# Cross-attention and feed-forward kernel: row scores in tiles of 128 rows, maxima issued by ACT, squares added by VectorE, a later split, and an earlier first projection

**Trace summary.** How to read it: one execution, slowest core, us unless ns; L and a number is a source line. 1 busy time by engine, 2 the same in 40 slices (tenths; PEclk the granted TensorE clock), 3 DMA queues, 4 the chain that set the end, 5 groups by cost and what they waited for, 6 DMA issues and landing times.

```text
span 409.2 us, 5481 instructions
## 1 busy us (share of the span) xinstructions
PE 377.0 (92%) x1942; PEld 193.5 (47%) x1962; DVE 309.4 (76%) x583; ACT 171.6 (42%) x312; POOL 64.0 (16%) x68
## 2 busy tenths in 40 slices
PE   8699999999989999998899999969999789599996
PEld 3446454646364646453344555545444333344342
DVE  1855878688878888856997789989849889799601
ACT  1213135554455545532554455556433552444200
POOL 4300000101010101010121033324222322300000
PEclk9789999999999999998999999999999899699999
DMA  8833862517575752120084000000000000001101
GB/s 238 297 105 74 158 191 79 172 32 169 138 160 152 175 140 74 53 75 2 1 127 80 2 1 2 1 1 2 0 2 0 0 0 2 1 0 54 51 26 53
DMA packets 27144, 29.53 MB, mean 72 GB/s; under 512 B 2598, under 2 KB 22214, under 8 KB 27116
## 3 DMA queue, kind: packets, MB, share of 16 engines
q1 hardware_dynamic: 22512, 22.64, 18.4%
q0 software_dynamic: 4176, 6.29, 9.0%
q10 hardware_dynamic: 428, 0.24, 0.3%
HBM read 23.42 MB, written 1.84 MB: 62 GB/s over the span
## 4 chain that ended last, share of the span: by engine, by line
PE 50%; DVE 21%; issue 8%; DMA 7%; SPq 7%; ACT 5%; POOL 1%; POOLq 0%; ACTq 0%; DVEq 0%
PE bank L1025 12%; PE bank L847 6%; PE bank L919 6%; PE bank L1065 5%; DMA kq_st<-max_sb 4%; PE bank L878 4%; PE bank L812 4%; DVE wqo L745 4%; PE bank L859 3%; PE bank L880 3%; SPq L239 3%; DVE row_max L569 3%; SPq L245 3%; DVE w_hat L624 2%; DVE ec_sb L751 2%
## 5 line engine op out<-in xcount | busy, mean ns | idle before, releaser
L1025 PE MATMUL bank<-q_part,w_sb 128*128 128x384 f16 (+1 forms) x512 | 101.9, 357 | 4.3 <-DVE w_sb L628 3.2
L569 DVE TENSOR_REDUCE row_max<-bank 112x1 f32<-112x375 f32 x128 | 65.3, 543 | 30.8 <-PE bank L859 30.3
L1025 PEld LDWEIGHTS bank<-q_part,w_sb 128*128 128x128 bf16 x512 | 50.1, 99 | 54.5 <-issue 3.6
L425 ACT ACTIVATE ec_sb<-bank 125x448 f32<-125x448 f32 x96 | 50.4, 546 | 45.0 <-PE bank L880 45.0
L353 POOL TENSOR_TENSOR ssq<-ssq,sq_sb 128x384 f32<-128x384 f32 (+1 forms) x30 | 35.8, 1192 | 58.6 <-ACT sq_sb L494 58.2
L878 PE MATMUL bank<-kq_st 98*125 98x448 bf16 x96 | 35.8, 373 | 7.2 <-DMA kq_st<-max_sb 5.2
L859 PE MATMUL bank<-kq_st 106*112 106x375 bf16 x128 | 35.7, 327 | 2.0 <-DVE row_max L569 1.2
L438 ACT ACTIVATE w_scale<-bank 128x512 bf16<-128x512 f32 x48 | 26.3, 595 | 25.9 <-remote 16.6
L880 PE MATMUL bank<-kq_st 106*125 106x448 bf16 x96 | 34.3, 357 | 0.0
L327 POOL TENSOR_TENSOR xo_t<-xo_t,q_rest 128x448 f32<-128x448 f32 x8 | 9.3, 1166 | 142.0 <-DVE q_rest L598 142.0
L847 PE MATMUL bank<-xo_t,wqo 128*128 128x448 f32 x64 | 28.6, 584 | 0.8 <-ACT xo_t L397 0.8
(11 more groups left out here) (90 smaller groups left out, 497.2 us busy)
## 6 DMA issues: line engine op xcount, KB each, us to landing
ec_sb<-ctx_t SPq DMA_DIRECT2D x8, 750.0 KB, 6.9
kq_st<-q_part SPq DMA_DIRECT2D x48, 112.0 KB, 3.1
kq_st<-k_part SPq DMA_DIRECT2D x48, 93.8 KB, 2.8
w_sb<-w_gu POOLq DMA_DIRECT2D x4, 1024.0 KB, 10.9
w_sb<-w_proj POOLq DMA_DIRECT2D x1, 2048.0 KB, 15.6
x_sb<-x SPq DMA_DIRECT2D x7, 256.0 KB, 7.7
out<-wqo SPq DMA_DIRECT2D x7, 256.0 KB, 2.0
wqo<-wq SPq DMA_DIRECT2D x1, 1024.0 KB, 9.8
```

The lines of the kernel that those rows point to most:

```text
L425: act.activation(e_v[:, c, g, :], bank[SC[u % 2]][0:KC, 0:RS], ACT.Exp).then_inc(exp_done, 1)
L569: dve.tensor_reduce(row_max[:, h:h + 1], bank[MX[h % 3]][0:S, 0:NKEY], AX_X, ALU.max).then_inc(mx_read, 1)
L1025: last = pe.matmul(bank[to][:, 0:width], w_gu_v[:, j // JM, c, col:col + P], x2t[:, half, c, first:first + width], start=(c == 0 and half ...
```

**Timings so far.**

| what | before |
|---|---|
| median of 3 runs | 410.54 us (408.95 to 411.13) |
| the profiled execution | 411.02 us, span 409.2 us |
| busy: PE, VectorE, ACT, GpSimd | 377.0, 309.4, 171.6, 64.0 us |
| attention, 55 to 197 us: PE busy, VectorE busy | 133.9, 111.5 of 142 us |
| feed-forward, 262 to 302 us: PE, VectorE | 36.0, 33.3 of 40 us |
| row scores (L859), 128 matmuls | 35.7 us busy, 327 ns each; 0.16 us each on the chain of waits |
| row maxima (L569), 128 reductions | 65.3 us busy, 543 ns |
| matmuls of 32 columns (L893), 192 | 563 ns each, 23.6 us busy |
| adds of squares (L353), GpSimd, 15 of 384 and 15 of 512 | 1119 and 1265 ns |
| VectorE in the attention, 98 to 200 us: w_hat L624, w_scale L606, w_sign L616 | 681, 411, 679 ns |
| the same, 218 to 350 us | 1092, 758, 926 ns (14, 13, 13 of them) |
| VectorE's f16 split (L751), 384 and 512 elements | 0.55 us undisturbed (733 ns mean to 350 us) and 682 ns |

**Computes.**

```python
# x: 8 x 112 x 512, context: 8 x 375 x 512, f32; 16 query heads of 32 in 4 groups, 4 key/value heads
Q = (layernorm(x) @ Wq) / sqrt(32);  K = ctx @ Wk;  V = ctx @ Wv
scores = einsum('bqghd,bkgd->bghqk', Q, K) + slope * (key - query)
w = softmax(where(mask, scores, neg))                  # row maximum is subtracted
x = x + einsum('bghqk,bkgd->bqghd', w, V).reshape(8, 112, 512) @ Wo

g, u = split(layernorm(x) @ ternary_quant(w_gate_up).T)  # 2 x 2048 hidden units
h = silu(g) * u
hn = h * rsqrt(mean(h * h, axis=-1) + eps)             # RMS norm over 2048
x = x + hn @ ternary_quant(w_proj).T
# ternary_quant: bf16, groups of 64: scale = mean|w|, then round(w / scale) to -1, 0, 1, times scale
```

**Change tried.** Row scores are computed in 7 x 2 tiles of 128 rows instead of 16 heads of 112. A tile that straddles two key groups takes two matmuls of 64 rows. The maxima's DMA is issued by ACT at the end of its block instead of by SP. The adds of squares go from GpSimd to VectorE, one block behind the product. ACT's f16 split of part 0 comes one block later and stands ahead of the square. The first projection waits for the second last product instead of the last one.

```diff
@@ -82,13 +82,15 @@
 BIG = 3.3895313892515355e38
 XROWS = 10
 KB_ROWS = 96 + XROWS
-MROWS = 2 * H
+
+NX = HS // P
+MROWS = 2 * NX
 KA_ROWS = 96 + 2
 A_, B_ = 0, 1
 
 K_STRIPS = {B_: (0, 0, 1), A_: (1, 2, 0)}
 Q_STRIPS = {B_: (0, 1, 0), A_: (1, 0, 2)}
-assert NT * P == TOK and NC * KC == NKEY and GU_CH == 4 * KD and sum(PART_TOK) == TOK
+assert NX * P == HS and NT * P == TOK and NC * KC == NKEY and GU_CH == 4 * KD and sum(PART_TOK) == TOK
 
 
 def layer(nc, x, ctx_t, mask, wq, wk, wv, wo, w_gu, w_proj, k_rows, q_rows, ident, group_mean, out):
...
@@ -249,10 +251,6 @@
                 sp.dma_start(k_st[96:97, b % 2, B_, :, :].rearrange("p g n -> p (g n)"),
                              mask_less[b:G * B:B, 0:NKEY]).then_inc(kb_in[b % 2], 16)
 
-            def max_to_rows(b):
-                sp.wait_ge(max_copied, b + 1)
-                sp.dma_start(q_st[96:KA_ROWS, b % 2, A_, :], max_sb[:, :]).then_inc(max_in[b % 2], 16)
-
             sp.dma_start(wk_sb[:, :, :], wk.rearrange("(c p) n -> p c n", p=P)).then_inc(wk_in, 16)
             load_ctx(0)
             load_x(0)
...
@@ -343,30 +339,15 @@
                     load_gate_up(b)
                 if b == 6:
                     pool.dma_start(w_pr_v[:, :, :], w_proj.rearrange("(c p) n -> p c n", p=P)).then_inc(w_in[KD], 16)
-            def add_square(part, j):
-
-                n = 16 * part + j
-                to = ssq[:, 0:PART_TOK[0]] if part == 0 else ssq[:, PART_TOK[0]:TOK]
-                pool.wait_ge(sq_done, n + 1)
-                if part or j > 1:
-                    pool.wait_ge(acc_done, 15 * part + j - 1)
-                pool.tensor_tensor(to, to, sq_sb[:, j % 2, 0:PART_TOK[part]], ALU.add).then_inc(acc_done, 1)
-
             def invert_rms(part):
                 tiles = len(PART_TILES[part])
                 pool.wait_ge(mean_sq, part + 1)
                 pool.tensor_tensor(rms[:, part, 0:tiles], rms[:, part, 0:tiles], half_pow[:, 0:tiles], ALU.pow) \
                     .then_inc(rms_done, 1)
 
-            for j in range(NJ):
-                if j in WO_AT:
-                    invert_deviation(WO_AT[j])
-                if j > 1:
-                    add_square(0, j - 1)
-            add_square(0, NJ - 1)
+            for n in sorted(WO_AT):
+                invert_deviation(WO_AT[n])
             invert_rms(0)
-            for j in range(1, NJ):
-                add_square(1, j)
             invert_rms(1)
 
         @block.scalar
@@ -384,6 +365,10 @@
                 act.activation(v_sb[0:KC, b % 2, :, :],
                                bank[from_bank][0:KC, 0:NC * G * DH].rearrange("p (c n) -> p c n", c=NC),
                                ACT.Copy).then_inc(v_copied, 1)
+
+            def max_to_rows(b):
+                act.wait_ge(max_copied, b + 1)
+                act.dma_start(q_st[96:KA_ROWS, b % 2, A_, :], max_sb[:, :]).then_inc(max_in[b % 2], 16)
 
             def k_high(b):
                 act.wait_ge(kt_done, b + 1)
@@ -415,6 +400,8 @@
             for t in range(4, NT):
                 copy_xt(t)
             for n in range(R, 2 * R):
+                if n == 6:
+                    max_to_rows(0)
                 scale_q(n)
 
             def exp(b, u):
@@ -464,6 +451,8 @@
                         x2_high(u // 4)
                     if b == 7 and u == 4:
                         copy_means(10)
+                if b + 1 < B:
+                    max_to_rows(b + 1)
                 if b in END_MEANS:
                     copy_means(END_MEANS[b])
                 copy_sums(b)
@@ -502,6 +491,8 @@
             for n in range(2 * NJ):
                 part, j = n // NJ, n % NJ
                 gate(part, j)
+                if n > NJ + 4:
+                    hid_high(0, n - NJ - 5)
                 if n > 0:
                     square((n - 1) // NJ, (n - 1) % NJ)
                 if n in TURN_AT:
@@ -510,10 +501,8 @@
                     copy_means(MEANS_AT[n])
                 if n + 1 in MEANS_AT:
                     double_abs(MEANS_AT[n + 1])
-                if n > NJ + 3:
-                    hid_high(0, n - NJ - 4)
             square(1, NJ - 1)
-            for j in range(NJ - 4, NJ):
+            for j in range(NJ - 5, NJ):
                 hid_high(0, j)
             for j in range(NJ):
                 hid_high(1, j)
@@ -564,12 +553,12 @@
                     dve.tensor_tensor(k_part[:, s, 2, :], k_rest[:, :], k_part[:, s, 1, :], ALU.subtract) \
                         .then_inc(k_split, 1)
 
-            def read_max(b, h):
-                dve.wait_ge(mx_done, H * b + h + 1)
-                dve.tensor_reduce(row_max[:, h:h + 1], bank[MX[h % 3]][0:S, 0:NKEY], AX_X, ALU.max).then_inc(mx_read, 1)
+            def read_max(b, i):
+                dve.wait_ge(mx_done, NX * b + i + 1)
+                dve.tensor_reduce(row_max[:, i:i + 1], bank[MX[i % 3]][:, 0:NKEY], AX_X, ALU.max).then_inc(mx_read, 1)
 
             def split_max(b):
-                dve.wait_ge(mx_read, H * (b + 1))
+                dve.wait_ge(mx_read, NX * (b + 1))
                 if b > 0:
                     dve.wait_ge(mt_done, b)
                 dve.tensor_scalar(neg_max[:, 0, :], row_max[:, :], -1.0, None, ALU.mult).then_inc(max_h, 1)
...
@@ -721,6 +710,15 @@
                 dve.scalar_tensor_tensor(out=hidden[part][:, j, :], in0=bank[2 + j % 2][:, 0:width], scalar=DOWN,
                                          in1=silu[:, j % 2, 0:width], op0=ALU.mult, op1=ALU.mult).then_inc(h_done, 1)
 
+            def add_square(part, j):
+
+                n = 16 * part + j
+                to = ssq[:, 0:PART_TOK[0]] if part == 0 else ssq[:, PART_TOK[0]:TOK]
+                dve.wait_ge(sq_done, n + 1)
+                if part or j > 1:
+                    dve.wait_ge(acc_done, 15 * part + j - 1)
+                dve.tensor_tensor(to, to, sq_sb[:, j % 2, 0:PART_TOK[part]], ALU.add).then_inc(acc_done, 1)
+
             def mean_square(part):
                 tiles = len(PART_TILES[part])
                 dve.wait_ge(sum_done, part + 1)
@@ -776,12 +774,15 @@
                     quantize(*HALF_AT[n])
                 if n in WO_AT:
                     add_attention(WO_AT[n])
+                if (n - 1) % NJ > 0 and n > 1:
+                    add_square((n - 1) // NJ, (n - 1) % NJ)
                 if n == NJ + 1:
                     mean_square(0)
                 if n == NJ + 2:
                     diagonals(0)
                 if n > NJ + 3:
                     split_step(0, n - NJ - 4)
+            add_square(1, NJ - 1)
             for j in range(NJ - 4, NJ + 1):
                 split_step(0, j)
                 if j == NJ - 3:
@@ -849,15 +850,21 @@
                 if chunks[-1] == KD - 1:
                     last.then_inc(q_done, 1)
 
-            def row_scores(b, h):
-                if h > 2:
-                    pe.wait_ge(mx_read, H * b + h - 2)
+            def row_scores(b, i):
+                if i > 2:
+                    pe.wait_ge(mx_read, NX * b + i - 2)
                 elif b > 0:
-                    pe.wait_ge(mx_read, H * b)
-                    if MX[h] == MT:
+                    pe.wait_ge(mx_read, NX * b)
+                    if MX[i] == MT:
                         pe.wait_ge(max_copied, b)
-                pe.matmul(bank[MX[h % 3]][0:S, 0:NKEY], q_st[0:KB_ROWS, b % 2, B_, h * S:(h + 1) * S],
-                          k_st[0:KB_ROWS, b % 2, B_, h // R, :], start=True, stop=True).then_inc(mx_done, 1)
+                at = 0
+                while at < P:
+                    g = (i * P + at) // RS
+                    to = min(P, (g + 1) * RS - i * P)
+                    last = pe.matmul(bank[MX[i % 3]][at:to, 0:NKEY], q_st[0:KB_ROWS, b % 2, B_, i * P + at:i * P + to],
+                                     k_st[0:KB_ROWS, b % 2, B_, g, :], start=True, stop=True)
+                    at = to
+                last.then_inc(mx_done, 1)
 
             def stacked(b):
                 pe.wait_ge(qb_in[b % 2], 48 * uses(b))
@@ -867,7 +874,7 @@
                 pe.wait_ge(max_split, b + 1)
                 if b > 0:
                     pe.wait_ge(max_copied, b)
-                pe.transpose(max_t, neg_max[:, :, :].rearrange("p a h -> p (a h)"), id16[0:S, 0:S]).then_inc(mt_done, 1)
+                pe.transpose(max_t, neg_max[:, :, :].rearrange("p a i -> p (a i)"), id16[:, :]).then_inc(mt_done, 1)
 
             def scores(b, u):
                 s, c, g = b % 2, u // G, u % G
...
@@ -980,8 +987,8 @@
                         if u == 1:
                             stacked(b + 1)
                         if u > 0:
-                            for h in range(H * (u - 1) // 11, H * u // 11):
-                                row_scores(b + 1, h)
+                            for i in range(NX * (u - 1) // 11, NX * u // 11):
+                                row_scores(b + 1, i)
                     if u == 3 and b + 2 < B:
                         keys(b + 2)
                     if u == 6:
...
@@ -1050,7 +1057,10 @@
```

(38 more changed lines are left out.)

**Predicted.** Bounds: PE, nearly without slack but for the maxima's copy, in attention; VectorE and its round trip with ACT in the feed-forward's second half. Terms of -5, -2, -4.5, -1 and -2.5 sum to -15, taken as 12.5: 398 us, range 393 to 404.

**Outcome.** The kernel now needs 5.1% less time.

The changed kernel takes 388.42 us (median of 4 runs, 387.24 to 388.53), the kernel before 409.75 us (406.31 to 411.13) beside it: a ratio of 0.9485, 95% interval 0.9421 to 0.9549. The profiled execution took 387.24 us, with a span of 385.3 us.

What follows compares the result with a forecast made beforehand.

Steps and rivals of the forecast that it cites:

- The maxima's DMA: Attention blocks: issued by ACT about 2 us sooner, it lands before PE's first scores need it, saving 5 us.
- Row scores in tiles of 128 rows: Attention blocks: paired 64-row matmuls overlap and cost about one, saving two matmuls a block over eight blocks, 2 us.
- That VectorE's reductions are off the attention's path: Attention blocks: VectorE's two reductions fewer a block, 8.7 us in all, are mostly off the path.
- That GpSimd's add is what stretches a VectorE operation: Feed-forward: a 1.26 us GpSimd add stretches the VectorE operation beside it; roughly 20 us of stretching goes, 18 of adds come.
- The second half: Feed-forward's second half, paced by VectorE and its round trip with ACT: unstretched operations and the later split save 4.5 us.
- the pair of quantising blocks: Feed-forward's second half: a pair of blocks in which VectorE quantises weights falls from 10.6 to about 9.2 us.
- the floor: Feed-forward's second half: PE's 41.8 us of work in that 48 us stretch is the next limit.
- The stretch before it: Feed-forward stretch ahead of the second half: the same move of adds and later split save 1 us.
- The hand-over: Between feed-forward and part 1's scaling: earlier projection and a prompt last add bring the sum of squares forward, saving 2.5 us.
- The 2.5 us taken off: Whole kernel: the 15 us sum of terms is cut to 12.5 us because freed waits rarely come back whole.
- The other side: Whole kernel: if stretching isn't GpSimd's doing, 18 us of adds come on top, about 414 us; chance of slower 0.03.

**Why the prediction was wrong, and where it was right.**

The main cause of the measured 21.3 us: PE no longer waits for VectorE and ACT in the feed-forward. Two parts of the change do it, ACT's later split and the adds on VectorE. With both undone the changed kernel (388.4 us) took 405.3 us, 16.9 us more; 2.8 of these come from part 0, which was that much longer than in the kernel before, with matmuls at a lower clock. Putting ACT's split back alone gave 395.7 us (+7.2), putting the adds back on GpSimd alone 394.8 us (+6.4). Most of the rest is the maxima's DMA, 392.3 us with SP issuing it again (+3.9). Cut by stages, 14.2 us of the gain lie in the feed-forward and 7.7 us in the attention and the stage behind it, of which some 0.8 us may be the clock. Predicted were 12.5 us, from terms of 15.

In what follows VectorE's products of gate and up are numbered 0 to 31, one a block: 0 to 15 are part 0, 16 to 31 part 1. The second half is product 20 to 31. The hand-over is from product 31 to the first scaling of part 1. In a quantising block VectorE also quantises weights.

- **The maxima's DMA, forecast 5 us as PE would no longer wait for its landing: right.** With it back on SP's queue, SP came to it 2.3 us after the maxima were copied, and by the trace the attention is 5.2 us longer (4.46 in five blocks, 0.74 in the stage behind them). The median rose by 3.9.
- **Row scores in tiles of 128 rows, where two pairs of 64-row matmuls were to cost two matmuls less a block, forecast 2 us: right in kind, too large.** With 16 heads of 112 rows back, five blocks are 1.1 us longer. The median moved by 0.3 us only, within the scatter. A pair took 0.35 us and one matmul of 128 rows 0.32, but the pair started 0.28 us after the matmul ahead of it and not 0.19. The Trainium skill, TensorE: Matmul & The Clock Gate, Part 3, says that matmuls in different parts of the array run concurrently; this trace agrees, by the same 0.35 us.
- **That VectorE's reductions are off the attention's path: right.** With the 112 rows back VectorE worked 4.7 us more in five blocks, and they were only 1.1 us longer, the two more matmuls a block included.
- **That GpSimd's add is what stretches a VectorE operation: right.** With the adds back on GpSimd, w_sign took 1.49 us beside an add of 1.36 us, against 0.42; with them on VectorE none of the quantising operations is stretched. The Trainium skill, SBUF — State Buffer, Who interferes with whom, says that a VectorE instruction with two SBUF inputs, or in a two-port mode, contends with a GpSimd one that reads SBUF, and that one with a single SBUF input outside those modes does not. The trace of the kernel before agrees: products read PSUM and one SBUF tile and stayed at 0.69 us beside the adds, while w_hat (two SBUF inputs) went from 0.68 to 1.77 us. w_sign has one SBUF input; no run here shows which mode it runs in.
- **The second half, forecast 4.5 us: the step that failed.** It gave 8.7 us. The term that was mis-sized is the pair of quantising blocks, which was to fall from 10.6 to "about 9.2 us"; it fell to 8.2. The parts behind it were right (1.1 us of stretching off, 0.61 us of waiting off, a 0.68 us add on, twice), and taken from 10.6 they give 8.5, not 9.2. The records of the fifteen VectorE operations in such a pair do add up to 9.2 us, but each starts before the record ahead of it ends: 0.6 us apart where a record lasts 0.69. A second number was too pessimistic as well, the floor: "PE's 41.8 us of work in that 48 us stretch is the next limit". It left room for 6 us, so it did not set the 4.5, but it was no floor: the same eleven blocks now take 39.40 us, with PE busy in all of it. PE's busy time of before was swollen by matmuls at a lower clock and by a queue that ran empty and filled again. Forty-eight matmuls took, before and after:

```profile
319.53 12.21 PE L1025 MATMUL bank<-q_part,w_sb 128*128 128x512 f16 x48
```

```profile
304.43 10.52 PE L1032 MATMUL bank<-q_part,w_sb 128*128 128x512 f16 x48
```

The Trainium skill, Perfetto Trace Analysis, Identifying the Most-Contended Engine, warns that matmul busy time tells little of how near PE is to its limit, as pipelined matmuls look smaller in a trace. This trace agrees with the warning, though the busy time erred the other way: 40.81 us before for what then took 39.40.
- **How it divides there.** From product 20 to 31 the kernels take 39.40 us as changed, 42.17 with the adds on GpSimd, 46.87 with the early split, 48.14 with both. So the later split is worth 6.0 to 7.5 us, the adds 1.3 to 2.8. The placing of one 0.52 us instruction in ACT's order is the larger part there: the early split waited for VectorE's scaling, the last operation but one of its block, and held up the silu that VectorE's next block begins with. Put later, it broke this round trip.
- **The stretch before it, forecast 1 us: too small.** Part 0 gave 3.3 us. PE was at 43.84 of 44 us busy in the first part of it, so nothing seemed to be had there; but VectorE had a date to keep, the last quarter of the quantised weights, which PE needs from product 12 on, and missed it by 3.2 us. With VectorE unstretched it misses by 0.8. A date like that stands as one line in the waits.
- **The hand-over, forecast 2.5 us from an earlier projection and a prompt last add: the size came out by luck.** It gave 2.2 us. The earlier projection, undone alone, changed nothing (8.55 us both ways). The early split makes it 9.5 us. The adds on VectorE, thought to shorten it, make it longer: 7.84 us with them on GpSimd alone. With the early split and the adds on GpSimd it took 9.53 us where the kernel before took 10.78; in the feed-forward those two differ only in the projection's wait. So the earlier projection may have a value while the others are undone, and has none beside them. How much of that 1.25 us is the wait stays open, as the eleven matmuls behind it took 4.90 us in the kernel before and 2.54 us in the other, and each kernel has one trace.
- **The 2.5 us taken off "since freed waits rarely come back whole": not borne out.** By the traces 5 us of DMA waits forecast gave 5.2, and the sum of all terms, 15 us, was itself too small against 21.3.
- **The other side, 414 us if the stretching were not GpSimd's,** did not come: the adds on VectorE won time.

**What to carry to other kernels.**

Before an engine's busy time is taken as the next limit, count its work: instructions times the start-to-start time of a stretch where they run close; a busy time full of gaps, or taken at a lower clock, is no floor. Where two engines work by turns, look for an instruction that waits for one of the other's last operations of a block and stands ahead of what the other's next block needs: putting it one block later was worth 7.2 us here, about as much as taking a whole engine's interference away (6.4). Adds on an idle engine are not free if they stretch a busy one.

**What the runs showed of the hardware.**

- A GpSimd add of 1.27 us stretched the VectorE operation that started during it where that one read SBUF alone: by 1.1 us when it started 0.04 us into the add, by 0.6 us when it started 0.5 us into it. One that read PSUM and one SBUF tile kept its time (0.55 us wholly beside an add). Where a w_hat operation had started just before the add, it kept its 0.68 us, and the add took 1.64 us and stretched the next operation. The same add on VectorE takes 0.61 us of its time. So the helper mostly cost the busy engine as much as the work itself or more. In the kernel before:

```profile
344.03 1.26 POOL L353 TENSOR_TENSOR ssq<-ssq,sq_sb 128x512 f32<-128x512 f32 x1 [3.92 <-ACT sq_sb L494]
344.08 1.77 DVE L624 TENSOR_TENSOR w_hat<-w_hat,w_sign 128x1024 bf16<-128x1024 bf16 x1
```

And with the adds alone back on GpSimd:

```profile
329.67 0.68 DVE L627 TENSOR_TENSOR w_hat<-w_hat,w_sign 128x1024 bf16<-128x1024 bf16 x1
329.83 1.64 POOL L354 TENSOR_TENSOR ssq<-ssq,sq_sb 128x512 f32<-128x512 f32 x1 [3.11 <-ACT sq_sb L497]
330.38 1.64 DVE L629 TENSOR_TENSOR w_hat<-w_hat,w_sb 128x1024 bf16<-128x1024 bf16 x1
```

- After a wait of PE of 3.2 us for the same weights, sixteen matmuls took 2.77 us in the kernel before, 4.28 us with the adds alone undone, and 5.30 us with the split undone as well. The same wait can cost nothing or 2.5 us more by the clock's level after it (granted clock from product 10 to 12: 1.00, 0.81, 0.67).
- The start of the kernel, up to the keys of batch 2, scatters from 54.7 to 58.6 us over eight traces. What changed under 1 us was only to be seen in stages cut behind it: there, most unchanged stages at the same granted clock agreed within 0.02 us from kernel to kernel. One of them, at a granted clock of 0.97 instead of 1.00, took 61.97 us instead of 61.15.
